# Second cross attention of a decoder: weights multiplied together ahead of the tokens

## The chip, the cores and the metric

One core of a Trainium2 chip runs the whole program. The metric is the device time in microseconds (us) of one launch. The engines are TensorE (PE in the profile, its weight loads PEld), VectorE (DVE), ScalarE (ACT), GpSimd (POOL) and SyncE (SP), which here only starts transfers. Each engine works through its own list of instructions in order and waits on semaphores.

## The reference

Sixteen sequences of 64 tokens and 128 features (1024 tokens) go through two decoder layers. Each sublayer is `x = x + f(layernorm(x))`: causal self attention, cross attention, a mixture of experts; then a linear recurrence, a second cross attention, a second mixture of experts with a search for each expert's top tokens. The change touches the second cross attention, with 8 heads of 64, a context of 64 tokens with 96 features for each sequence, and a mask over the context:

```python
q = (x @ W_q).reshape(b, n, HEADS, DIM_HEAD)          # W_q 128 x 512
k = (context @ W_k).reshape(b, j, HEADS, DIM_HEAD)    # W_k  96 x 512
v = (context @ W_v).reshape(b, j, HEADS, DIM_HEAD)    # W_v  96 x 512
sim = jnp.einsum('bihd,bjhd->bhij', q, k) * scale
sim = jnp.where(mask[:, None, None, :], sim, max_neg)
attn = jax.nn.softmax(sim, axis=-1)
out = jnp.einsum('bhij,bjhd->bihd', attn, v).reshape(b, n, INNER)
return out @ W_o + b_o                                # W_o 512 x 128
```

## The kernel before

All is in fp32. Tokens lie in 8 tiles of 128 (two sequences a tile), worked in two halves of 4 tiles; X is the residual, XN the normed tokens, XT those turned (features by tokens). A product on TensorE in fp32 shows as two records (two passes over its columns). PSUM has eight banks of 128 x 512 fp32. The order of the work on each engine is written out by hand, as a list of calls at the end of each engine's function.

The stages that the change and the prediction speak of, in order of time:

- **Start (0 to 27.6 us).** Projections of the first attention; queries, keys and values go out to DRAM and back to change their layout (`store`, `load` on SyncE). Meanwhile `context` turns the context tokens (CTXT), `mask_context` makes the masked copy CTXTM, `keys0`/`values0` serve the first cross attention, and `power` squares a matrix for the recurrence: TensorE and ScalarE take turns on it (L839, L1478). `widen_queries` (L1461 on ScalarE) is the last that the first attention's `scores(0)` (L771) waits for.
- **First attention (to 50.1).** VectorE's `row_max` and `subtract_max`, ScalarE's exponentials and copies, TensorE's products.
- **Between the attentions (50.1 to 72.7).** Outputs go through DRAM again. TensorE fills time with products that nothing reads (`keep_fed`, `keep_busy`: L786, L780), and with `keys_values1(0..7)`: keys (L682) and values (L685) of the second cross attention, which need the context alone. `cross0_q`, `cross0_scores` (L864) and VectorE's `cross0_sub` (L1959) are the first cross attention.
- **Mixture of experts and recurrence (to 144.1).** `keys_values1(8..11)` stand among the recurrence's `widen` and `read_out`.
- **Second cross attention (144.1 to 186).** `keys_values1(12..15)`, `transpose_xn(4, h)` (XT of each half), `queries1` (4 products of 512 columns a half, L982), then for each tile t: `scores1(t)` (mask product L1000, 16 head products L1008), VectorE's `subtract_max1` (L2050, L2053), ScalarE's `exponentials1`, VectorE's `probs1` (L2061, L2062), GpSimd's `weigh_probs` (L537), TensorE's `transpose_probs1` (L1018), ScalarE's `copy_probs1` (L1558), `weigh_values1` (L1032), ScalarE's `copy_values1` (two), `project_out` (4 products, L1045), VectorE's `add1` (L2067). Among them VectorE ends the recurrence's second half (`add_states(1, 0..3)`, L2036 and on), `ln_moments` and `ln_apply` for the norms; fillers (`keep_fed_late`, 15 products) stand between.
- **Second mixture (from 186).** It opens with `up1(0, 0, 0)` (L1060), behind `project_out(7)` in TensorE's list; the other half's norm waits for `add1(7)`.

## Time and profile before

| what | us |
|---|---|
| median of 3 runs (252.87 to 254.51) | 253.0 |
| span of the profiled execution, first to last instruction | 251.2 |
| TensorE busy in it | 235.4 |
| VectorE busy | 172.5 |
| ScalarE busy | 142.2 |
| GpSimd busy | 79.1 |

The profile has no time of its own for the execution beside the span; the median of the runs is 1.8 us above it, which is what lies around the span. Busy time counts overlapping instructions of an engine once; a matmul's record is longer than the time until the next one may start, so prices of products are taken from start to start. TensorE's clock is given as a share of 2.4 GHz.

### The profile page before, as it was taken

The page shows a single profiled execution, that of the slowest core. Times are in us where ns is not written, and L with a number is a line of the kernel's source. Part 1 is how long each engine was busy: PE and PEld are TensorE (multiplying, and loading weights), DVE is VectorE, ACT ScalarE, POOL GpSimd, SP SyncE. Part 2 cuts the span into 40 slices and gives each one's busy share as a digit, 9 for nine tenths or more (in the row PEclk, how much of TensorE's full clock was granted, in tenths as well). Part 3 has the DMA queues.
Part 4 walks back from the last instruction along what each step waited for, and adds up shares of the span by engine and source line. Part 5 has one row for each costly group of instructions (what it writes and reads, how often), then busy time and mean ns, then how long its engine had stood idle before and what let it go on. Part 6 is the DMA issues. An engine that isn't in the chain of part 4 may idle for free.

```text
span 251.2 us, 5580 instructions
## 1 busy us (share of the span) xinstructions
PE 235.4 (94%) x2036; PEld 158.7 (63%) x2041; DVE 172.5 (69%) x574; ACT 142.2 (57%) x297; POOL 79.1 (32%) x137
## 2 busy tenths in 40 slices
PE   8997899999899999999998899999798999999995
PEld 8546577765454666665664545497676576579765
DVE  5472899855958724644326999788645888778995
ACT  0756698953345759765764366665565635433360
POOL 4897910010110656438583131282410000000000
PEclk9999999999999999999999999999999999999999
DMA  4888960406900000000000000000000000000002
GB/s 135 177 194 244 305 168 3 133 36 159 271 2 0 3 3 0 1 0 3 0 1 3 0 1 3 0 5 3 4 0 4 0 0 0 3 1 0 3 0 84
DMA packets 22343, 12.23 MB, mean 49 GB/s; under 512 B 11320, under 2 KB 21309, under 8 KB 22317
## 3 DMA queue, kind: packets, MB, share of 16 engines
q1 hardware_dynamic: 21277, 11.53, 16.8%
q0 software_dynamic: 80, 0.20, 0.8%
q8 instruction: 16, 0.26, 0.5%
q10 hardware_dynamic: 960, 0.16, 0.4%
q14 instruction: 10, 0.08, 0.1%
HBM read 8.74 MB, written 3.15 MB: 47 GB/s over the span
## 4 chain that ended last, share of the span: by engine, by line
PE 48%; DVE 2%; ACT 2%; issue 1%; POOL 0%; DVEq 0%
PE bank L1060 11%; PE bank L1072 10%; PE bank L982 3%; PE bank L1045 3%; PE bank L943 2%; PE bank L963 2%; PE bank L1032 2%; PE bank L924 2%; PE bank L682 1%; PE bank L685 1%; PE bank L1018 1%; PE bank L911 1%; PE bank L1008 1%; PE bank L792 1%; PE bank L660 1%
## 5 line engine op out<-in xcount | busy, mean ns | idle before, releaser
L448 POOL TENSOR_TENSOR rs<-rs,halves 128x4 f32<-128x4 f32 x14 | 14.3, 1022 | 78.0 <-DVE rs L1841 62.1
L524 POOL TENSOR_TENSOR X<-X,att 128x128 f32<-128x128 f32 x72 | 30.6, 460 | 13.1 <-ACT att L1533 13.1
L1060 PE MATMUL bank<-XT,Wb 128*128 128x512 f32 x64 | 29.6, 597 | 0.0
L2001 DVE SCALAR_TENSOR_TENSOR att<-bank,cols,att 128x512 f32<-128x512 f32 x18 | 13.5, 749 | 22.6 <-ACT att L1522 16.6
L1072 PE MATMUL bank<-Wb,att 128*128 128x128 f32 x224 | 27.4, 278 | 0.0
L1072 PEld LDWEIGHTS bank<-Wb,att 128*128 128x128 f32 x224 | 25.9, 192 | 1.5 <-issue 0.8
L1573 ACT ACTIVATE att<-bank 128x512 f32<-128x512 f32 x32 | 18.0, 601 | 8.3 <-PE bank L1060 8.1
L1533 ACT ACTIVATE att<-bank,comb 128x128 f32<-128x128 f32 x72 | 20.2, 379 | 4.1 <-PE bank L943 3.8
L943 PEld LDWEIGHTS bank<-W2a,att 128*128 128x128 f32 x144 | 18.2, 191 | 6.2 <-issue 4.3
L1522 ACT ACTIVATE att<-bank,cols 128x512 f32<-128x512 f32 x18 | 12.6, 698 | 12.8 <-DVE att L2001 7.4
L1581 ACT ACTIVATE big<-bank 128x512 f32<-128x512 f32 x14 | 8.4, 597 | 18.9 <-PE bank L1072 18.9
L943 PE MATMUL bank<-W2a,att 128*128 128x128 f32 x144 | 18.9, 278 | 0.0
L911 PE MATMUL bank<-XT,W1a 128*128 128x512 f32 x36 | 18.3, 603 | 0.0
L924 PE MATMUL bank<-XT,W3a 128*128 128x512 f32 x36 | 18.2, 595 | 0.0
L1848 DVE TENSOR_SCALAR XN<-X,mv,rs 128x128 f32<-128x128 f32 x48 | 14.1, 356 | 5.2 <-POOL rs L448 4.9
L1060 PEld LDWEIGHTS bank<-XT,Wb 128*128 128x128 f32 x64 | 11.3, 191 | 10.0 <-issue 8.4
L2139 DVE SCALAR_TENSOR_TENSOR X<-big,rt,X 128x128 f32<-128x128 f32 x56 | 15.4, 347 | 0.8 <-ACT big L1581 0.5
L537 POOL TENSOR_TENSOR Es<-Es,sm 128x512 f32<-128x512 f32 x8 | 8.3, 1043 | 15.0 <-DVE sm L2062 14.9
L1400 ACT ACTIVATE XT<-bank 128x512 f32<-128x512 f32 x12 | 7.2, 603 | 8.3 <-PE bank L660 8.3
L1936 DVE TENSOR_REDUCE mx<-bank 128x8 f32<-128x512 f32 x16 | 10.4, 684 | 2.1 <-PE bank L771 2.1
L1826 DVE BATCH_NORM_STATS2 stats<-X 128x6 f32<-128x128 f32 x48 | 10.4, 280 | 1.8 <-DMA X<-in_x 1.6
L660 PE MATMUL bank<-ident,XN 128*128 128x128 f32 x48 | 9.6, 296 | 1.3 <-ACT QKVT L1543 0.7
(233 smaller groups left out, 476.8 us busy)
## 6 DMA issues: line engine op xcount, KB each, us to landing
o_scratch<-big SPq DMA_DIRECT2D x2, 512.0 KB, 2.8
Wb<-in_L_ffn_W SPq DMA_DIRECT2D x1, 1024.0 KB, 5.5
Wb<-in_L_ffn_W SPq DMA_DIRECT2D x8, 128.0 KB, 5.2
X<-in_x SPq DMA_DIRECT2D x2, 256.0 KB, 3.1
k_scratch<-QKVT SPq DMA_DIRECT2D x1, 512.0 KB, 4.1
q_scratch<-QKVT SPq DMA_DIRECT2D x1, 512.0 KB, 5.0
Wb<-k_scratch SPq DMA_DIRECT2D x1, 512.0 KB, 4.9
v_scratch<-QKVT SPq DMA_DIRECT2D x1, 512.0 KB, 6.7
```

The costliest lines, as they stand in the source:

```text
L448: nc.gpsimd.tensor_tensor(rs[:, 0, cut], rs[:, 1, cut], halves[:, :], ALU.pow).then_inc(l_root[h], 1)
L524: nc.gpsimd.tensor_tensor(X[:, h * HT + t, :], X[:, h * HT + t, :], part0[:, i % 2, t, :], ALU.add).then_inc(f_acc, 1)
L911: mm(bank[i % 2][:, :], W1a[:, e, :], XT[:, half(h)], start=True, stop=True).then_inc(f_h1, 1)
L924: mm(bank[2 + i % 2][:, :], W3a[:, e, :], XT[:, half(h)], start=True, stop=True).then_inc(f_h3, 1)
L943: last = mm(bank[4 + i % 2][:, t * P:(t + 1) * P], hid0[:, i % 2, t * P:(t + 1) * P], W2a[:, e, :], start=not shared, stop=True, skip_grou ...
L1060: mm(bank[i % 4][:, :], W1b[:, e, f * P:(f + 1) * P], XT[:, half(h)], start=True, stop=True).then_inc(m_up, 1)
L1072: last = mm(bank[4 + h][:, t * P:(t + 1) * P], hid[:, e % 2, f, tile], W2b[:, e, f, :], start=(f == 0), stop=(f == F1 - 1))
L1533: AF(part0[:, i % 2, t, :], bank[4 + i % 2][:, t * P:(t + 1) * P], ACT.Copy, scale=comb[:, tt, e:e + 1]).then_inc(f_part, 1)
L1573: AF(hid[:, e % 2, f, half(h)], bank[i % 4][:, :], ACT.Gelu).then_inc(m_gelu, 1)
L1848: V.tensor_scalar(XN[:, t, :], X[:, t, :], mv[:, t, 0:1], rs[:, 0, t:t + 1], ALU.subtract, ALU.mult).then_inc(xn_ready[h], 1)
L2001: V.scalar_tensor_tensor(hid0[:, i % 2, :], bank[2 + i % 2][:, :], cols[:, 14 + e:15 + e], sil0[:, :], ALU.add, ALU.mult).then_inc(f_h, 1)
L2139: last = V.scalar_tensor_tensor(X[:, t, :], ys[:, e, t, :], rt[:, 9, t, e:e + 1], X[:, t, :], ALU.mult, ALU.add)
```

## The change

For each head g, `W_q[g] W_k[g]^T` (128 x 96) takes the place of separate query and key weights: two TensorE steps, `fold_keys_turned` (8 tiles turned) and `fold_keys` (8 products), at the start. `context1(0..15)` multiplies this with the masked context: 16 products of 512 columns in place of 8 for keys and 8 for queries. Scores are then one product of a sequence's 64 tokens (XT as the stationary side, 64 columns of the array) with 512 columns (8 heads by 64 context tokens). In the same way `W_v[g] W_o[g]` (96 x 128) is made in `fold_values_turned` and `fold_values`, `context1(16..31)` multiplies it with the context, a sequence at a time (two products that write 64 partitions each and stream 512 columns), and `project_out` takes probabilities straight to outputs: 8 products a tile that write 64 partitions each. `queries1`, `weigh_values1`, `copy_values1` and all fillers of the two later places go. `add1` takes two tiles at once. The load of W_q moves on SyncE's queue to right behind W_v, ahead of the first `store`. All lists are rewritten around this.

```diff
+            sp.dma_start(Wq1[:, :], w["L1_xattn_W_q"]).then_inc(ld_q1, 16)
...
+            def fold_keys_turned():
+                pe.wait_ge(ld_x0, 80)
+                pe.wait_ge(ld_q1, 16)
+                pe.wait_ge(v_copied, 2)
+                for hp in range(NHP):
+                    nc.tensor.transpose(bank[4][:, hp * DC:(hp + 1) * DC], Wk1[:, hp * P:(hp + 1) * P], ident[0:DC, 0:DC])
+                for hp in range(NHP):
+                    last = nc.tensor.transpose(bank[7][:, hp * P:(hp + 1) * P], Wq1[:, hp * P:(hp + 1) * P], ident[:, :])
+                last.then_inc(fold_psum, 1)
+
+            def fold_keys():
+                pe.wait_ge(fold_ready, 2)
+                pe.wait_ge(prep_act, 3)
+                for hp in range(NHP):
+                    for h2 in range(2):
+                        rows = slice(h2 * DH1, (h2 + 1) * DH1)
+                        last = mm(bank[h2][0:DC, hp * P:(hp + 1) * P], WkT[rows, hp, :], WqT[rows, hp, :],
+                                  start=True, stop=True)
...
+            def context1(j):
...
+                b = KV_BANK[j]
+                if j < 2 * H1:
+                    h, g = j // H1, j % H1
+                    last = mm(bank[b][:, :], WKQ[g % 2][:, g // 2 * P:(g // 2 + 1) * P], CTXTM[:, half(h)],
+                              start=True, stop=True)
                 else:
+                    n = j - 2 * H1
+                    for h2 in range(2):
+                        last = mm(bank[b][h2 * S:(h2 + 1) * S, :], CTXT[:, n * S:(n + 1) * S], WVO[h2],
+                                  start=True, stop=True)
...
             def scores1(t):
...
+                for b2 in range(2):
+                    rows, first = slice(b2 * S, (b2 + 1) * S), t * P + b2 * S
+                    mm(bank[t % 3][rows, :], onesb[rows, 0:S], per_col(maskrow[rows, first:first + S], H1),
+                       start=True, stop=False, skip_group_check=True)
+                for b2 in range(2):
+                    rows, first = slice(b2 * S, (b2 + 1) * S), t * P + b2 * S
+                    last = mm(bank[t % 3][rows, :], XT[:, first:first + S], K1F[:, :, first:first + S],
+                              start=False, stop=True, skip_group_check=True)
                 last.then_inc(c_scores, 1)
...
+            def project_out(t):
                 pe.wait_ge(c_trc, t + 1)
+                pe.wait_ge(kv_ready, kv_done(2 * H1 + 2 * t + 1))
...
                 for hp in range(NHP):
                     for b2 in range(2):
+                        last = mm(bank[OUT_BANK[t // 2 % 2]][b2 * S:(b2 + 1) * S, t % 2 * D:(t % 2 + 1) * D],
+                                  PTs[:, t % 2, hp * P + b2 * S:hp * P + (b2 + 1) * S],
+                                  V1F[:, 2 * t + b2, hp * D:(hp + 1) * D],
+                                  start=(hp == 0), stop=(hp == NHP - 1), skip_group_check=True)
                 last.then_inc(c_wo, 1)
```

The new lists, where the prediction speaks of them (`ctx` is `context1`, `S` `scores1`, `T` `transpose_probs1`, `P` `project_out`):

```
TensorE, start: ssm_operands, fold_keys_turned, keys0(0), keys0(1), fold_keys, values0(0), power(1), power(2),
  values0(1), ctx(0), power(3), power(4), power(5), scores(0)
TensorE, between: transpose_probs(12), (13), ctx(1), weigh_values(6), sums_by_token(0), outputs_by_token(0),
  transpose_probs(14), (15), ctx(2), weigh_values(7), ctx(3), ctx(4), ctx(5), transpose_xn(1, 0, 7), ctx(6), cross0_q(0),
  fold_values_turned, cross0_scores(0), ctx(7), outputs_by_token(1), sums_by_token(1), fold_values(0), cross0_transpose(0)
TensorE, second cross attention: read_out(1), ctx(16) to ctx(19), transpose_xn(4, 0, 3), ctx(20), S(0), S(1), ctx(21),
  S(2), ctx(22), ctx(23), ctx(24), T(0), ctx(25), P(0), ctx(26), ctx(27), S(3), ctx(28), T(1), ctx(29),
  transpose_xn(4, 1, 4), P(1), S(4), T(2), ctx(30), S(5), P(2), ctx(31), T(3), P(3), S(6), T(4), S(7), P(4), T(5), P(5),
  T(6), P(6), transpose_xn(5, 0, 4), T(7), P(7), up1(0, 0, 0)
ScalarE, its end: copy_probs1(6), copy_xt(5, 0, 4), copy_probs1(7), gelu(0, 0, 0)
VectorE, start: project(1), mask_copy, fold_keys_turned, mask_context, fold_keys, widen_keys(2), widen_keys(3), ctx(0),
  widen_queries, cross0_v, row_max(0)
VectorE, second cross attention: states_apply(1), subtract_max1(0), add_states(1, 0), add_states(1, 1), probs1(0),
  subtract_max1(1), add_states(1, 2), add_states(1, 3), ln_moments(4, 1), subtract_max1(2), probs1(1), ln_apply(4, 1),
  subtract_max1(3), probs1(2), probs1(3), add1(0), subtract_max1(4), subtract_max1(5), probs1(4), add1(1),
  ln_moments(5, 0), subtract_max1(6), probs1(5), subtract_max1(7), ln_apply(5, 0), probs1(6), probs1(7), add1(2), add1(3)
```

Between the attentions, `fold_values` and `context1` stand where `keys_values1(0..7)` and the fillers stood, and `context1(12..15)` stand where `keys_values1(8..11)` stood. ScalarE copies all results of `context1` but 0, 4 and 6, which VectorE copies.

## Rows read from the trace of the kernel before

**Rows 1.** Stages: length; busy PE, PEld, DVE, ACT, POOL (us); clock; DMA share, GB/s.

```profile
0.00:27.60 27.60, 23.80 (x126) 17.51 (x128) 13.25 (x39) 13.56 (x28) 21.06 (x40) 1.00 0.80 200
...
50.10:72.70 22.60, 20.80 (x165) 11.44 (x155) 15.07 (x53) 9.68 (x18) 3.10 (x3) 1.00 0.46 130
...
144.10:186.00 41.90, 39.21 (x691) 26.98 (x692) 32.47 (x101) 26.17 (x52) 14.80 (x14) 1.00 0.01 2
```

**Rows 2.** The chain that ended last: start us, us, what, records.

```profile
117.75 1.78 PE bank L943 x16
...
152.61 0.65 PE bank L792 x3
...
175.33 1.05 POOL Es L537
```

**Rows 3.** Timeline, second cross attention: start, busy us, engine, line [idle before <-releaser].

```profile
144.08 1.02 PE L682 MATMUL bank<-maskf,Wk 96*128 96x512 f32 x2
...
144.94 1.02 PE L685 MATMUL bank<-Wv,CTXT 96*128 96x512 f32 x2
...
167.22 0.66 PE L1018 MATMUL bank<-ident,Es 128*128 128x128 f32 x4
...
167.71 1.06 PE L1045 MATMUL bank<-Wo,V 128*128 128x128 f32 x8
...
168.70 0.69 PE L1032 MATMUL bank<-PTs,big 64*64 64x64 f32 x32
...
177.12 0.60 ACT L1558 ACTIVATE PTs<-bank 128x512 f32<-128x512 f32 x1 [0.48 <-PE bank L1018]
...
185.84 1.88 PE L1060 MATMUL bank<-XT,Wb 128*128 128x512 f32 x4
```

**Rows 4.** Timeline of TensorE: products that use halves of the array.

```profile
26.41 1.13 PE L771 MATMUL bank<-big,Wb 64*128 64x256 f32 x8
27.35 0.41 PE L762 MATMUL bank<-causal,perm 64*128 64x512 bf16 x2
...
73.70 0.73 PE L864 MATMUL bank<-K0T,QKVT 128*64 128x64 f32 x16
74.37 1.06 PE L890 MATMUL bank<-cols,XT 128*128 128x8 f32 x8
```

**Rows 5.** Timeline, the start, up to the first attention's scores.

```profile
16.78 1.96 PE L727 MATMUL bank<-CTXT,Wk 96*128 96x512 f32 x4 [0.52 <-issue]
...
20.00 0.71 PE L839 MATMUL bank<-Apow 128*128 128x128 f32 x4 [0.38 <-ACT Apow L1442]
...
21.19 0.94 PE L839 MATMUL bank<-Apow 128*128 128x128 f32 x6 [0.47 <-ACT Apow L1478]
...
25.55 0.71 ACT L1461 ACTIVATE Wb<-V,evens 128x512 f32<-128x512 f32 x1
...
27.55 0.69 DVE L1936 TENSOR_REDUCE mx<-bank 128x8 f32<-128x512 f32 x1 [1.01 <-PE bank L771]
```

**Rows 6.** Timeline, between the attentions.

```profile
61.22 0.42 DVE L1959 TENSOR_REDUCE sm<-bank 128x4 f32<-128x256 f32 x1 [1.77 <-PE bank L864]
```

**Rows 7.** Timeline of VectorE in the second cross attention.

```profile
149.99 0.43 DVE L2036 TENSOR_SCALAR QKVT<-XN 128x512 f32<-128x512 f32 x1
...
153.35 0.87 DVE L1826 BATCH_NORM_STATS2 stats<-X 128x6 f32<-128x128 f32 x4
...
154.75 0.68 DVE L2050 TENSOR_REDUCE sm<-bank 128x8 f32<-128x512 f32 x1
...
156.07 1.11 DVE L1848 TENSOR_SCALAR XN<-X,mv,rs 128x128 f32<-128x128 f32 x4
157.10 0.68 DVE L2061 TENSOR_REDUCE sm<-Es 128x8 f32<-128x512 f32 x1
...
157.93 0.64 DVE L2050 TENSOR_REDUCE sm<-bank 128x8 f32<-128x512 f32 x1
...
180.39 0.20 DVE L2062 RECIPROCAL sm<-sm 128x8 f32<-128x8 f32 x1
```

More of the change, by code:

```diff
@@ L352, in decoder_kernel, with kv_done @@
         SHIFTS = (((1, A1T), (2, A2T), (3, A3T)), ((4, A4T), (8, A8T), (12, A12T)), ((16, A16T), (32, A32T), (48, A48T)))
-        def kv_bank(j):
-            return (0, 1, 3)[j % 3] if j < 8 else j % 4
+        KV_BANK = (4, 1, 3, 1, 0, 2, 3, 1, 3, 2, 0, 1) + (0, 1, 2, 3, 4, 5, 0, 1) + (4, 5) * 6
+        KV_DVE = (0, 4, 6)
+        def kv_done(j):
+            return sum(1 for i in range(j + 1) if i not in KV_DVE)
+        OUT_BANK = (7, 3)
         def early(tile):
@@ new lines, in fold_keys, with fold_values_turned @@
+            def fold_keys():
[6 more added lines that the diff above has]
+                                  start=True, stop=True)
+                last.then_inc(fold_psum, 1)
+            def fold_values_turned():
+                pe.wait_ge(a_trc, NU)
+                for hp in range(NHP):
+                    last = nc.tensor.transpose(bank[4][:, hp * DC:(hp + 1) * DC], Wv1[:, hp * P:(hp + 1) * P],
+                                               ident[0:DC, 0:DC])
+                last.then_inc(vo_psum, 1)
@@ new lines, in fold_values @@
+            def fold_values(part):
+                if part == 0:
+                    pe.wait_ge(vo_ready, 1)
+                    pe.wait_ge(ld_rows, 80)
+                    pe.wait_ge(kv_dve, 2)
+                for hp in range(2 * part, 2 * part + 2):
+                    for h2 in range(2):
+                        rows = slice(h2 * DH1, (h2 + 1) * DH1)
+                        last = mm(bank[4 - 4 * h2][0:DC, hp * P:(hp + 1) * P], WvT[rows, hp, :], Wo1[rows, hp, :],
+                                  start=True, stop=True)
+                last.then_inc(vo_psum, 1)
@@ L677, in keys_values1 @@
[L677 to L685 removed]
+                if j in (2, 5):
+                    pe.wait_ge(a_sub, NU)
@@ L1002, in scores1 @@
[L1002 to L1010 removed]
+                    pe.wait_ge(mask_ready, 3)
@@ L1130, in _ @@
             values0(1)
+            context1(0)
             power(3)
@@ L1288, in _ @@
             scores1(2)
-            transpose_xn(4, 1, 6)
-            keep_fed_late(3)
-            queries1(1, 0)
+            context1(22)
+            context1(23)
+            context1(24)
             transpose_probs1(0)
-            queries1(1, 1)
-            queries1(1, 2)
-            queries1(1, 3)
+            context1(25)
+            project_out(0)
+            context1(26)
+            context1(27)
             scores1(3)
-            weigh_values1(0)
+            context1(28)
+            transpose_probs1(1)
@@ L1650, in _ @@
             values_out(6)
+            context1(1)
             copy_probs(14)
@@ L2158, in _ @@
             project(1)
+            mask_copy()
+            fold_keys_turned()
             mask_context()
+            fold_keys()
             widen_keys(2)
             widen_keys(3)
+            context1(0)
             widen_queries()
@@ L2200, in _ @@
             ln_apply(1, 0)
-            values1(1)
-            values1(3)
+            context1(4)
+            context1(6)
             cross0_sub(0)
@@ L2263, in _ @@
             states_apply(1)
+            subtract_max1(0)
             add_states(1, 0)
             add_states(1, 1)
+            probs1(0)
+            subtract_max1(1)
             add_states(1, 2)
@@ L2268, in _ @@
             ln_moments(4, 1)
-            subtract_max1(0)
-            ln_apply(4, 1)
-            probs1(0)
-            subtract_max1(1)
             subtract_max1(2)
             probs1(1)
+            ln_apply(4, 1)
+            subtract_max1(3)
             probs1(2)
-            subtract_max1(3)
+            probs1(3)
+            add1(0)
             subtract_max1(4)
-            add1(0)
-            probs1(3)
+            subtract_max1(5)
+            probs1(4)
             add1(1)
-            probs1(4)
-            subtract_max1(5)
+            ln_moments(5, 0)
+            subtract_max1(6)
+            probs1(5)
+            subtract_max1(7)
+            ln_apply(5, 0)
+            probs1(6)
+            probs1(7)
             add1(2)
-            subtract_max1(6)
             add1(3)
-            probs1(5)
-            probs1(6)
-            subtract_max1(7)
-            add1(4)
-            ln_moments(5, 0)
-            probs1(7)
-            add1(5)
-            ln_apply(5, 0)
-            add1(6)
-            add1(7)
             ln_moments(5, 1)
```

412 lines of the change are left out of this document (186 added, 226 removed).

## The prediction

> **What bounds the kernel now.** I read the page first (TensorE is busiest by far), then the busy times by stage, the chain that ended last, and timelines of the stages that the change touches. The stage table [rows 1] says where TensorE has room: 3.8 us idle of 27.6 at the start, 1.8 of 22.6 between the attentions, 2.7 of 41.9 in the second cross attention, at clock 1.00 in all three. So work added to TensorE soon shows. The chain [rows 2] runs mostly on TensorE, but late in the second cross attention it passes through GpSimd too (1.05 us for a tile's probabilities).
>
> At the start TensorE is busy and yet not the last to end: it and ScalarE take turns on the squarings, TensorE waiting 0.38 and 0.47 us for the first two copies; ScalarE's `widen_queries` (25.55) stands behind `power(4)`'s copy in its list, and VectorE's first row maximum (27.55) waits 1.01 us for the scores that need it [rows 5]. From there VectorE paces the first attention, so that what delays 27.55 delays everything.
>
> In the second cross attention VectorE starts `add_states(1, 0)` at 149.99, the first `subtract_max1` only at 154.75, and ends the last `probs1` at 180.6 [rows 7]; `up1(0, 0, 0)` starts at 185.84 [rows 3], 5.2 us later, for weighting, turning, copying, two products and the copy between. The first scores come late because XT, four query products and their copies stand ahead of them.
>
> **Prices.** One product of 512 columns, two passes: 0.86 (144.08 to 144.94). Four turned tiles: 0.49 (167.22 to 167.71) [rows 3]. Products of 128 columns: 1.78 for 16 passes, 0.22 each [rows 2]. A change of the array's tiling: eight such passes followed by 64 x 64 tiles take 0.99 (167.71 to 168.70) [rows 3], against 0.89: 0.10.
>
> Products that use half of the columns and stream 512 are not in the trace. One end: the two halves run side by side, 0.86 a pair. Other end: one after the other, 1.72. Near rows [rows 4]: row halves with 256 columns, 8 passes in 0.94, where one after the other they would need 1.72; column halves with 64 columns, 16 passes in 0.67, of which 0.10 is the change behind them, where at the same pace by column they would need 0.86 one by one and 0.43 side by side. The long ones overlap fully, the short ones lose about 0.14 once a group. I take 0.86 a pair, 0.89 for a `project_out` (8 x 0.22, two at a time).
>
> **The start: +1.2 us.** New on TensorE ahead of the first scores: 8 turned tiles 1.0; 8 fold products in row halves, 0.9 and two changes, 1.1; `context1(0)` 0.86: 3.0 us. Idle spots ahead of `power(3)` take 0.52 + 0.38 + 0.47 = 1.4 of it [rows 5]; about 0.3 more, an estimate, goes where `power(3)`'s result lay ready while ScalarE widened keys. Waits behind it take none: those steps only take turns and move as a whole. Left 1.2; the bounds are 0 (all hidden) and 3.0 (nothing hidden). VectorE's four fold copies, its context copy and `mask_copy` lie in waits for transfers, at no cost; without that cover they would be 3.4 (five at about 0.68, as a pass over 512 elements in [rows 7]), about the upper bound. The moved load goes out ahead of the first `store`, which waits for ScalarE's copies of the keys; 256 KB more ahead of it I put at 0, at most 1.3 us by the stage's 200 GB/s [rows 1].
>
> **Between the attentions: -0.5.** Ahead of the first cross attention's scores ten fillers go (0.65 for three [rows 2], 2.1 in all); two more contexts and a turning of W_v come (1.7 + 0.5). TensorE's work is the same, but what stood ahead of `outputs_by_token(0)` shrinks: five fillers (1.1) for one context. That is 0.2 and a change or two, and it reaches the maximum at 61.22, which waited 1.77 us for TensorE [rows 6]; the other fillers stood where the scores wait for ScalarE, and leaving them lets `cross0_q` start a little earlier. Bounds: -1.1 (five fillers, the context hidden) and +0.9 (a context more on the path). The fold of W_v and W_o runs while VectorE normalizes.
>
> **The second cross attention: +1.7.** `context1(12..15)` replace like for like, so TensorE gets there as before, at 144.08. Its list up to `project_out(3)`: 16 contexts 13.8; two turnings of XN 1.0; six scores at 0.21 (mask, one pass in bf16 like a filler's, 0.65 for three [rows 2]) + 0.10 + 0.86 = 1.17, 7.0; four turnings of probabilities 2.0; four `project_out` 3.6: 27.4. Nineteen changes of tiling outside the scores: 1.9. One wait, for the copy of tile 3's probabilities (0.60 [rows 3] and the way there): 0.8. In all 30.0, ending at 174.1. VectorE is not last until then. The first scores are through at 150.6 (four contexts 3.4, turning 0.5, a context 0.9, scores 1.2, four changes 0.4, landing 0.15); from there VectorE's list needs 18.3 us to `add1(1)`, which waits for `project_out(3)`: six `subtract_max1` 7.9, five `probs1` 4.2, `add_states(1)` 3.4 (149.99 to 153.35), `ln_moments` 1.4, `ln_apply` 1.0, `add1(0)` 0.4 [rows 6, 7]. That is 168.9.
>
> From 174.1 VectorE's list decides, by [rows 7]: landing 0.15, `add1(1)` 0.42 (128 x 256 elements as in [rows 6]), `ln_moments` 1.40 (153.35 to 154.75), `subtract_max1(6)` 1.32 (154.75 to 156.07), `probs1(5)` 0.83 (157.10 to 157.93), `subtract_max1(7)` 1.32, `ln_apply` 1.03, `probs1(6)` 0.83: 7.3, at 181.4. Then, each behind the other: GpSimd 1.1 [rows 2], turning tile 6 0.5, copy 0.8, `project_out(6)` 0.9, turning XN 0.6, turning tile 7 0.5, two copies 0.9 (XT stands ahead of tile 7's probabilities on ScalarE), `project_out(7)` 0.9: 6.2. `up1` at 187.6 against 185.84: +1.7. `add1(3)`, the second half's norm and the search behind it move by as much.
>
> What is won, scores four microseconds sooner and two copies a tile fewer, goes into scores of 1.17 each, which now stream all 512 columns for each sequence, and into eleven contexts between the first scores and `project_out(3)`. The bounds of this term: -0.8 if changes cost nothing, +24 if no halves overlap (26 pairs at 0.86).
>
> One page of the Trainium skill speaks against the change: TensorEngine Tiling (Array Packing), section Tiling Modes, says under Key Properties that changing the tiling mode drains TensorE. It gives no price; by the 0.10 of the rows the new list pays that 25 times up to `project_out(3)`, six of them inside the scores; without it the list would be 2.5 us shorter.
>
> **Sum.** +1.2 - 0.5 + 1.7 = +2.4. The span 251.2 becomes 253.6; with the 1.8 us around it that stands against the median, 255.4.
>
> **Rivals.**
> - *A. Changes of tiling are hidden* (not slower). The products ahead of a change and behind it follow on each other without a gap, as the other weights are loaded by then: 2.5 off TensorE's list, the term becomes -0.8, total -0.1: 252.9. It decides if gaps at changes are under 0.03. For it: a product of 512 columns lasts long enough to hide a load, and the row measured is one of 128 columns; against it: 0.99 against 0.89 [rows 2, 3].
> - *B. Long halves overlap in part.* If they lose a third, as the 64-column ones (0.57 for 0.43) [rows 4], 26 pairs cost 0.28 more each: +7.4, 262.8; with no overlap 22.4 above the forecast, 278. Against it: the 256-column row halves. The Trainium skill's page TensorE: Matmul & The Clock Gate, section Part 3: Packing small matmuls, has three column tiles of 512 columns at 2.38 times one, not 3 (no row here shows that length); by that a pair would be an estimated 1.08 and the time 261.
> - *C. VectorE alone sets the end* (faster). If TensorE is 5 us shorter than summed (a `project_out(3)` by 168.9), VectorE goes through: 168.9 + 7.1 is the end of `probs1(6)`, 176.0, 6.2 more is 182.2: -3.6; with -0.5 and +1.2, -2.9: 250.1. For it: scores start four microseconds sooner; against it: 27.4 us of products.
> - *D. The clock falls.* Fillers are gone, and from 174 TensorE idles a third of the time. At 1.2 GHz the 3 us of products on the path from 181.4 and the first of the mixture double: +3 to +6 more, about 259.5. Against it: 1.00 in every stage [rows 1], with gaps in the old one too.
>
> **Chances.** The forecast 0.51, own range 253.6 to 257.2; A 0.20; B 0.12; C 0.12; D 0.05. One per cent, 2.5 us, is about what a measurement can tell from no change. The forecast lies just inside: 0.28 within, 0.23 slower. A gives 0.16 within, 0.04 faster (with the start hidden too). Faster: 0.12 + 0.04 = 0.16. Within: 0.44. Slower: 0.23 + 0.12 + 0.05 = 0.40. The range 249.6 to 258.5 takes in A, C and the forecast with its start bounds (0 to 3.0), and leaves out B and most of D, 0.16 in all.
>
> **What would show it.** First row maximum at 28.7 (27.55 before). The first `subtract_max1` at about 151, plus the shift of 0.7. A pair of long halves 0.86 from start to start; 0.1 at each change. TensorE without idle from there to about 174 plus shift, then idling, with VectorE's list without gaps. The forecast is wrong if VectorE shows no waits for scores between 165 and 175 (C), if start to start of a `context1(16..)` is over 1.0 (B), or if the clock row leaves 1.00 (D).

## The result: slower, by twice the forecast

| | median us | executions | ratio to before (95%) |
|---|---|---|---|
| before | 253.69 | 4 (252.87 to 254.51) | |
| changed | 257.58 | 4 (257.40 to 258.55) | 1.018 (1.0147 to 1.0212) |
| before, again | 252.94 | 17 (252.81 to 254.22) | |
| changed, again | 258.06 | 5 (257.76 to 258.67) | 1.0192 (1.0173 to 1.0211) |

I go by the second pair, which has more executions: 5.1 us, 1.9%, where 2.4 were forecast. The time is inside the wide range (249.6 to 258.5) and outside the forecast's own (253.6 to 257.2), and "within 1%", which had most of the chance (0.44), did not happen.

The second cross attention of the changed kernel as a stage, from the first context behind `read_out(1)` to `up1` (columns as in [rows 1]: length, busy PE, PEld, DVE, ACT, POOL, clock, DMA share and GB/s):

```profile
146.50:191.40 44.90, 39.98 (x286) 18.15 (x285) 33.39 (x97) 23.89 (x40) 14.87 (x14) 1.00 0.00 1
```

TensorE's busy time in this stage grew by 0.8 us (39.21 to 39.98) and the stage by 3.0 (41.9 to 44.9): 2.2 us of what was lost is waiting, and 4.1 of the stage's 4.9 us of it stand at its end. The 39.21 before hold 15 fillers, an estimated 3.2 us at 0.65 for three [rows 2]; so the work that is needed grew by about 4 us, and 3.2 of that took the fillers' place. The clock is 1.00 in this stage and in the two that the change touches ahead of it.

The start: TensorE by time, and VectorE's first row maximum (start, busy, [idle before <- what ended it]):

```profile
19.10 1.12 PE L688 MATMUL bank<-PTs 64*96 64x128 f32 x16
...
22.23 0.94 PE L895 MATMUL bank<-Apow 128*128 128x128 f32 x6 [0.47 <-ACT Apow L1506]
...
25.84 0.94 PE L895 MATMUL bank<-Apow 128*128 128x128 f32 x6 [0.47 <-ACT Apow L1506]
27.35 0.49 PE L895 MATMUL bank<-Apow 128*128 128x128 f32 x2 [0.58 <-ACT Apow L1506]
...
29.19 1.29 DVE L1965 TENSOR_REDUCE mx<-bank 128x8 f32<-128x512 f32 x2 [1.95 <-PE bank L845]
```

The row maximum is 1.64 later than in [rows 5]. The fold's products (L688) stand ahead of the squarings (L895), and the waits for ScalarE's copies ahead of three squarings are still there, unfilled. Between the attentions (timeline of TensorE and VectorE):

```profile
52.95 0.65 PE L887 MATMUL bank<-ident,big 16*128 16x16 f32 x4 [0.74 <-DMA big<-o_scratch]
...
63.29 0.42 DVE L1988 TENSOR_REDUCE sm<-bank 128x4 f32<-128x256 f32 x1 [1.77 <-PE bank L920]
```

The maximum of [rows 6] is 2.07 later, 0.43 on top of the start's 1.64. The timeline of TensorE in the second cross attention:

```profile
146.56 0.64 PE L758 MATMUL bank<-Wv,CTXT 96*64 96x512 f32 x1
...
147.47 0.59 PE L758 MATMUL bank<-Wv,CTXT 96*64 96x512 f32 x1
147.48 0.59 PE L758 MATMUL bank<-V,CTXT 96*64 96x512 f32 x1
...
148.33 0.59 PE L758 MATMUL bank<-Wv,CTXT 96*64 96x512 f32 x1
...
151.75 0.40 PE L1046 MATMUL bank<-maskrow,onesb 64*64 64x512 bf16 x2
152.08 1.08 PE L1050 MATMUL bank<-big,XT 128*64 128x512 f32 x4
153.09 0.40 PE L1046 MATMUL bank<-maskrow,onesb 64*64 64x512 bf16 x2
...
165.91 0.66 PE L1059 MATMUL bank<-ident,Es 128*128 128x128 f32 x4 [0.17 <-POOL Es L543]
...
176.48 1.09 PE L1072 MATMUL bank<-big,PTs 128*64 128x128 f32 x16 [0.69 <-ACT PTs L1582]
...
182.96 0.66 PE L1059 MATMUL bank<-ident,Es 128*128 128x128 f32 x4 [1.25 <-POOL Es L543]
...
190.30 1.09 PE L1072 MATMUL bank<-big,PTs 128*64 128x128 f32 x16 [0.74 <-ACT PTs L1582]
191.32 1.13 PE L1088 MATMUL bank<-XT,Wb 128*128 128x512 f32 x2
```

The two halves of a context (L758) start 0.01 apart, and the next context follows 0.86 behind (147.47 to 148.33). One tile's scores take 1.34 (151.75 to 153.09). TensorE then waits 0.17 ahead of tile 1's turning, 0.69 ahead of `project_out(3)`, and 4.1 in five waits between 181.7 and `up1` (1.25, 0.69, 0.70, 0.69 and 0.74, of which the first and the last are shown), which comes 5.48 later than in [rows 3]. From `read_out(1)` (143.22 before, 145.61 after) to `up1` are 45.71 us against 42.62: **+3.1** for this stage. The timeline of VectorE shows it waiting for TensorE ahead of `subtract_max1(5)` and `add1(1)`:

```profile
173.51 0.69 DVE L2079 TENSOR_REDUCE sm<-bank 128x8 f32<-128x512 f32 x1 [1.52 <-PE bank L1050]
...
177.69 0.42 DVE L2096 TENSOR_TENSOR X<-bank,X 128x256 f32<-128x256 f32 x1 [1.93 <-PE bank L1072]
```

The chain of waits (start, duration, what), though, runs on VectorE up to 164.7 and joins TensorE at 165.91, behind GpSimd:

```profile
158.66 1.69 DVE QKVT L2071
...
164.81 1.06 POOL Es L543
```

L2071, the predicated copy of `add_states(1, 2)`, took 0.74 before. So there were two readings of this stage, TensorE's list or VectorE's, and the experiments begin there.

### The profile page after: what moved, and what is told of

It reads as the page before. It is cut to its first block, busy times and chain, and to the rows that moved or that the text cites. A ratio compares the mean times of both kernels' runs of the same rounds, so it can differ in the third digit from the quotient of the medians.

```text
span 256.8 us, 4822 instructions
## 1 busy us (share of the span) xinstructions
PE 240.0 (93%) x1671; PEld 152.9 (60%) x1671; DVE 176.3 (69%) x575; ACT 142.5 (56%) x291; POOL 79.5 (31%) x137
## 4 chain that ended last, share of the span: by engine, by line
PE 42%; DVE 7%; ACT 2%; issue 1%; POOL 1%; DVEq 0%
PE bank L1088 11%; PE bank L1098 10%; PE bank L758 3%; PE bank L1001 2%; PE bank L1072 2%; PE bank L1021 2%; PE bank L982 2%; PE bank L1050 2%; PE bank L753 1%; PE bank L969 1%; DVE sm L2079 1%; PE bank L668 1%; PE bank L1059 1%; DVE Es L2082 1%; DVE sm L2089 1%
## 5 line engine op out<-in xcount | busy, mean ns | idle before, releaser
L1471 ACT ACTIVATE big<-bank 128x512 f32<-128x512 f32 x29 | 16.9, 601 | 10.3 <-PE bank L758 8.4
L1561 ACT ACTIVATE att<-bank,comb 128x128 f32<-128x128 f32 x72 | 20.3, 381 | 4.0 <-PE bank L1001 4.0
L1597 ACT ACTIVATE big<-bank 128x512 f32<-128x512 f32 x14 | 8.4, 597 | 18.9 <-PE bank L1098 18.9
L1865 DVE TENSOR_SCALAR XN<-X,mv,rs 128x128 f32<-128x128 f32 x48 | 14.8, 370 | 4.6 <-POOL rs L454 4.4
L758 PE MATMUL bank<-Wv,CTXT 96*64 96x512 f32 x32 | 15.7, 602 | 0.0
L758 PE MATMUL bank<-V,CTXT 96*64 96x512 f32 x32 | 15.7, 602 | 0.0
```

The lines of the kernel that those rows point to most:

```text
L758: last = mm(bank[b][h2 * S:(h2 + 1) * S, :], CTXT[:, n * S:(n + 1) * S], WVO[h2], start=True, stop=True)
L1471: AF(dst, bank[KV_BANK[j]][:, :], ACT.Copy).then_inc(kv_ready, 1)
L1561: AF(part0[:, i % 2, t, :], bank[4 + i % 2][:, t * P:(t + 1) * P], ACT.Copy, scale=comb[:, tt, e:e + 1]).then_inc(f_part, 1)
L1865: V.tensor_scalar(XN[:, t, :], X[:, t, :], mv[:, t, 0:1], rs[:, 0, t:t + 1], ALU.subtract, ALU.mult).then_inc(xn_ready[h], 1)
```

## The experiments

Each was timed beside the kernel before on the same chip; the changed kernel is 258.06. The ratio is that of the means. "Stage" is the time from `read_out(1)` to `up1` in the profiled execution (45.71), which leaves out what happened ahead of it.

| kernel | median us | ratio (95%) | first row max | stage |
|---|---|---|---|---|
| changed, again | 258.06 | 1.0192 (1.0173 to 1.0211) | 29.22 | 45.71 |
| bias_first | 258.75 | 1.0223 (1.0190 to 1.0256) | 29.18 | 45.46 |
| mask_wide | 257.36 | 1.0179 (1.0151 to 1.0207) | 29.15 | 44.91 |
| wide_bias | 256.81 | 1.0137 (1.0117 to 1.0157) | 29.32 | 44.32 |
| start_spread | 257.26 | 1.0171 (1.0141 to 1.0202) | 28.63 | 45.71 |
| no_fold | 257.70 | 1.0183 (1.0151 to 1.0216) | 28.29 | 47.83 |
| before_nofill | 255.46 | 1.0068 (1.0043 to 1.0094) | 27.42 | 42.59 |
| tail_early | 257.65 | 1.0186 (1.0160 to 1.0213) | 29.19 | |
| late_norm | 257.34 | 1.0168 (1.0155 to 1.0181) | 29.24 | 44.80 |
| all_late | 254.76 | 1.0073 (1.0048 to 1.0098) | 28.40 | 42.96 |
| ctx_late | 257.37 | 1.0156 (1.0136 to 1.0176) | 29.13 | 45.56 |
| ctx_late_fed | 256.91 | 1.0150 (1.0137 to 1.0163) | 29.14 | 44.44 |
| best | 254.44 | 1.0054 (1.0035 to 1.0072) | 28.44 | 43.61 |
| best2 | 252.02 | 0.9975 (0.9949 to 1.0001) | 28.44 | 39.55 |
| best3 | 251.45 | 0.9931 (0.9912 to 0.9950) | 28.54 | 39.55 |

**Both kernels once more.** 

> The changed kernel once more, untouched, for a second profile. Its profiled execution above was its slowest (span 256.8), that of the kernel before its fastest (251.2), so 5.6 us between the two profiles stand against 3.9 us between the medians. If the rest is spread between executions, this profile has a span of 255 to 256, and the part that shrinks is where transfers are waited for (the sums by token at 52.95, the outputs by token at 64.60), while the stages that TensorE sets (from 146.6 to 179.5) keep their lengths within 0.1. If the 5.6 are the change, the span is 256.8 again.

> The kernel before once more, untouched, for a second profile. If its first profile was on the fast side, the span is 251.5 to 253 and the marks that move are those behind transfers (first row maximum 27.55, sums by token 50.77, outputs by token 61.77); if not, 251.2 and the same marks within 0.1.

The spans were 256.9 and 251.0, so the difference is the change, less what varies: both profiles of the changed kernel show the slowest execution of their group, 0.6 and 1.0 above its median. The sums by token start 23.8 and 23.9 us behind the first row maximum in them, and 23.3 in the profiles of the next two runs, where the same wait for the transfer is 0.24 and 0.26 instead of 0.74 and 0.93. These 0.5 to 0.7 us belong to the execution.

**Who sets the second cross attention.** GpSimd's list:

```diff
-weigh_probs(0)
 add_bias(0)
+weigh_probs(0)
 root(5, 1)
```

> The changed kernel with GpSimd's add_bias(0) ahead of weigh_probs(0), so that it no longer runs beside the predicated copy of add_states(1, 2), which took 1.76 us there against 0.73 before. Theory that TensorE sets the end of the second cross attention (it waits 0.17 in all before the turning of tile 1 at 165.9, and 0.69 after): the predicated copy goes back to 0.7, VectorE is 1.0 us earlier behind it, and the time falls by 0.2 or less. Rival, by the chain of waits, which runs on VectorE from 153.2 to 164.7: the whole 1.0 us comes off the time.

The mask product of `scores1`:

```diff
-mm(bank[t % 3][rows, :], onesb[rows, 0:S], per_col(maskrow[rows, first:first + S], H1), ...
+mm(bank[t % 3][rows, :], onesb[:, 0:S], per_col(maskrow[:, first:first + S], H1), ...
```

> The changed kernel with the mask product of scores1 over all 128 rows instead of one half of the rows for each sequence (the masked value is halved so that the sum over the rows stays): it then has the tiling of the product behind it, 128 rows by 64 columns. Theory that a change of tiling is what makes a tile's scores take 1.34 us (0.33 from mask to main product, 1.01 from there on) and not 1.07: 0.21 and 0.86 where a context or project_out stands beside them, six tiles ahead of project_out(3), and the time falls by 1.2 to 1.6 us. Rival, that the switch from bf16 to fp32 or the wide product itself costs the 0.27: the steps stay 0.33 and 1.01 and the time stays.

> Both edits at once: the mask product over 128 rows, and add_bias(0) ahead of weigh_probs(0). With the mask product alone TensorE waited 0.82 us ahead of the turning of tile 1, for GpSimd's weighting, which waited for probs1(1), which stood behind the predicated copy of 1.76 us. Theory that this wait is the hold-up between GpSimd and VectorE, hidden before because TensorE was the later one: now that TensorE's list is shorter, moving add_bias brings 0.7 where alone it brought 0.2; wait ahead of tile 1 under 0.2, from read_out(1) to up1 44.1 to 44.3 us (44.91 with the mask product alone, 45.71 in the changed kernel), time 256.2 to 256.7. Rival, that VectorE's own list is the limit there whatever GpSimd does: wait 0.7 to 0.8 again, 44.9, time as with the mask product alone.

The timeline of VectorE in bias_first, then that of TensorE in mask_wide and in wide_bias:

```profile
157.91 0.73 DVE L2071 COPY_PREDICATED QKVT<-QKVT,XN 128x512 f32<-128x512 int32 x1
```

```profile
150.81 0.39 PE L1046 MATMUL bank<-maskrow,onesb 128*64 128x512 bf16 x2
151.03 1.03 PE L1050 MATMUL bank<-big,XT 128*64 128x512 f32 x4
151.89 0.39 PE L1046 MATMUL bank<-maskrow,onesb 128*64 128x512 bf16 x2
...
164.82 0.66 PE L1059 MATMUL bank<-ident,Es 128*128 128x128 f32 x4 [0.82 <-POOL Es L543]
```

```profile
164.39 0.66 PE L1059 MATMUL bank<-ident,Es 128*128 128x128 f32 x4
```

Moving the bias gave VectorE its 1.0 us back and the stage 0.25: the chain's VectorE stretch was not the limit, TensorE was 0.17 behind it all along. (The median even rose: three of the six executions had a mean granted clock of 0.987 and took 2 us longer than the other three, which took 257.6 to 257.9; more on that below.) With the mask product in the tiling of its neighbour the steps fell from 0.33 and 1.01 to 0.22 and 0.86: a change of tiling costs 0.11 to 0.15. But only 0.8 came through, since TensorE now waited 0.82 for tile 1's probabilities. With both edits that wait was gone and the stage was 1.39 shorter, more than the 0.25 and 0.80 apart. Two limits stood within 0.2 us of each other, and either edit alone ran into the other one. This rests on the stages; the times, which also hold what varies ahead of the stage, do not show it (the medians of the executions at full clock are 0.4, 1.1 and 1.4 below 258.06).

**The start.** TensorE's list:

```diff
 keys0(1)
-fold_keys()
 values0(0)
 power(1)
+fold_keys()
 power(2)
 values0(1)
-context1(0)
 power(3)
+context1(0)
 power(4)
```

> The changed kernel with two steps of TensorE's list at the start moved: fold_keys from ahead of values0(0) to behind power(1), context1(0) from ahead of power(3) to behind it. Nothing is left out. Theory that the start costs 1.64 us because TensorE still waits for ScalarE's copies ahead of power(2), power(4) and power(5) (0.47, 0.47 and 0.58) while the fold's work stands elsewhere: placed in two of these waits it hides 0.9 to 1.3 us more, the first row maximum comes at 27.9 to 28.3 (29.2 in the changed kernel, 27.5 before), and the time falls by as much. Rival, that the transfer of the queries or VectorE's copies of the fold set the first scores: first row maximum not before 28.8, time within 0.3 of the changed kernel.

> The changed kernel without the key fold at the start: eight turned tiles, eight products and four copies on VectorE are left out, and the contexts take the weights as loaded; context1(0) stays where it is. It shows what the start's term of the sum costs to the end. Theory that TensorE's order at the start sets the first scores and that only the waits of 0.52, 0.38 and 0.26 us take new work: with 0.87 us left (context1(0)) the first row maximum comes at 27.6 to 27.9 (29.2 with the fold, 27.5 before), and the time falls by 1.3 to 1.6, all of it kept to the end. Rival, that a later wait gives the start's loss back (the transfer of the first half's outputs, exposed by 0.2 to 0.7 ahead of the sums by token): the first row maximum moves and the time falls by less than 0.8.

The timeline of TensorE in start_spread:

```profile
20.58 0.71 PE L895 MATMUL bank<-Apow 128*128 128x128 f32 x4 [0.38 <-ACT Apow L1462]
21.22 1.12 PE L688 MATMUL bank<-PTs 64*96 64x128 f32 x16
22.27 0.94 PE L895 MATMUL bank<-Apow 128*128 128x128 f32 x6
...
24.38 1.02 PE L753 MATMUL bank<-maskf,Wk 96*128 96x512 f32 x2
25.27 0.94 PE L895 MATMUL bank<-Apow 128*128 128x128 f32 x6
```

The two waits of 0.47 are filled, but the 0.38 ahead of `power(1)`, which the fold had covered, is back. The row maximum came 0.6 earlier, half of what I expected, and the time fell by 0.8. Without the fold (no_fold leaves it out and works with the weights as loaded) it came 0.9 earlier, not 1.3 to 1.6: what is left, 0.7, is `context1(0)`. In three of its six executions, the profiled one among them, the clock fell (0.987) and they took 258.8. The other three took 256.6, 1.4 less than the changed kernel: the start's loss is kept to the end. That is 0.5 more than the row maximum shows; it may be the varying wait of the sums by token, which was not there in no_fold's profile.

**Fillers.** The kernel before, without its `keep_fed`, `keep_busy` and `keep_fed_late` calls.

> The kernel before without any of its filler products (15 products of ones between the attentions and 15 in the recurrence and behind), which the change leaves out as well; they compute nothing that is used. The prediction's step: the way to the maximum at 61.22 gets shorter, time 0.2 to 1.0 lower. Theory from the trace of after: the sums by token (50.77) wait for the transfer of the first half's outputs, which the fillers only covered, so 61.22 and 61.77 stay within 0.2 and the time too. Rival: TensorE's granted clock falls under 0.99 without them, and the time is 1 us higher or more.

Its timeline of TensorE, and two stretches (columns as in [rows 1]):

```profile
60.55 0.75 PE L849 MATMUL bank<-ident,OT 128*128 128x128 f32 x4
...
64.33 1.97 PE L881 MATMUL bank<-V,QKVT 64*64 64x128 f32 x16 [0.47 <-ACT QKVT L1496]
```

```profile
50.10:64.00 13.90, 10.95 (x110) 6.69 (x99) 8.42 (x25) 5.71 (x12) 1.05 (x1) 0.93 0.43 134
64.00:72.70 8.70, 8.37 (x24) 4.23 (x25) 6.66 (x29) 2.07 (x4) 2.05 (x2) 0.52 0.48 123
```

Both the step and the rival happened. The way is shorter (maximum at 60.66 instead of 61.22, outputs of the second half at 60.55 instead of 61.77; 0.13 of that was there at the first row maximum), and the sums by token did not wait for their transfer in this execution. Then the granted clock falls, `cross0_values` takes 1.97 instead of 1.09, and the kernel loses 2.4 us by the median. All twelve executions were below full clock (0.967 to 0.993) and took 252.9 to 258.4. The changed kernel has the contexts in the fillers' places: it keeps the clock, and it does not get the shorter way.

**The end of the stage.** Two reorderings behind `project_out(5)`. tail_early brings the experts' first products forward; late_norm takes the first half's norm out of VectorE's way (VectorE's part of the edit):

```diff
 probs1(4)
+probs1(5)
 add1(1)
-ln_moments(5, 0)
 subtract_max1(6)
-probs1(5)
 subtract_max1(7)
-ln_apply(5, 0)
 probs1(6)
 probs1(7)
+ln_moments(5, 0)
 add1(2)
+ln_apply(5, 0)
 add1(3)
```

> The changed kernel with another order from project_out(5) on: XN's first half is turned ahead of tile 6's probabilities, the first two up1 stand in the waits for the copies of tiles 6 and 7, tile 7's probabilities are turned right behind project_out(6), and the second expert's up1 of the first half come ahead of the turning of the second half; the list behind keeps its work between two counts. Nothing is left out. Theory that from 181.7 to 191.3 TensorE idles 4.1 us (1.25, 0.69, 0.70, 0.69, 0.74) with work at hand that only its order holds back, and that TensorE sets the end from there: the time falls by 1.7 to 2.5 us. Rival, that VectorE's search and what follows it set the end: under 0.5.

> The changed kernel with another order on VectorE behind probs1(4): probs1(5) ahead of add1(1), and the first half's norm (ln_moments(5, 0), ln_apply(5, 0)) behind probs1(7) instead of in between; GpSimd's root of it behind the last weighting, the turning of XN behind project_out(7). Nothing is left out. Theory: from 177.7 VectorE's list sets the end, and 2.5 us of norm stand in it ahead of the last two tiles' probabilities, while what ends last is the way over add1(3), the second half's norm and the search. add1(3) then comes at 188.5 to 189.0 (191.5 in the changed kernel) and the time falls by 1.6 to 2.8. Rival: TensorE's expert products set the end; up1 waits longer for XT, and the time falls by less than 0.5 or rises.

The chain of tail_early at the last count (start, duration, what), then the timeline of VectorE and TensorE in late_norm:

```profile
231.97 0.10 PE bank L1130
232.09 0.23 DVE cnt L2156
```

```profile
188.69 0.42 DVE L2096 TENSOR_TENSOR X<-bank,X 128x256 f32<-128x256 f32 x1 [1.22 <-PE bank L1072]
189.84 1.98 PE L1088 MATMUL bank<-XT,Wb 128*128 128x512 f32 x4 [0.69 <-ACT XT L1420]
```

tail_early gained 0.4, as its rival said: the last count starts 87.0 us behind `read_out(1)`, 86.9 in the changed kernel, so the search ends no earlier for the products done ahead, and from the last count (231.97) the chain runs on VectorE, which waits for the search, not for the products. late_norm brought `add1(3)` 2.25 earlier and `up1` 0.91, counted from `read_out(1)`, and the time fell by 0.7 instead of 1.6 to 2.8: there the chain runs on the products to the end. Neither edit alone brings what it frees, so both ways have to come earlier.

**Four edits together** (mask_wide, bias_first, start_spread, late_norm). 

> The changed kernel with the four edits together: the mask product over 128 rows, add_bias(0) ahead of weigh_probs(0), the fold spread over the waits of the start, and the norm behind the last tiles. If they add up: 1.25 (the first two, measured together), 0.8 (the third) and 1.6 to 2.8 off 258.06, 253.2 to 254.4, which is level with the kernel before or up to 1.4 above it. If the norm's edit is worth nothing: 255.5 to 256.5.

254.76: 3.3 us off the changed kernel, just above the expected interval, where the parts add up to 1.25 + 0.8 + 0.7 = 2.75.

**The contexts ahead of `project_out(3)`.** `context1(27..31)` moved back in TensorE's and ScalarE's lists, the last three into the waits behind `project_out(4)`.

> The changed kernel with the contexts of the value side for tiles 5 to 7 (context1(27) to context1(31)) moved back in TensorE's and ScalarE's lists, three of them behind project_out(3), into the waits for copies of tiles 5 and 6; only project_out of their own tile needs them. Nothing is left out. Theory that sixteen contexts, 13.8 us, ahead of project_out(3) are what makes the second cross attention 3.1 us longer, and that TensorE sets project_out(3): it comes 1.0 to 2.0 us earlier (176.5 in the changed kernel; TensorE now waits up to 2 us for tile 1's probabilities), the moved contexts cost nothing in waits of 0.7 and 1.25, and the time falls by 1.0 to 1.8. Rival, that VectorE's list sets project_out(3) as well: under 0.5.

> The run with the contexts moved back, with eight filler products (one pass in bf16 each, 1.7 us, on a free bank, used by nothing) in TensorE's wait of 1.90 us ahead of the turning of tile 1. In that run the passes behind the wait took twice their time (turning 1.07 us, project_out 1.88), at a granted clock of 0.79 from 166 to 172. Theory that the wait lets the clock fall: with the fillers the turning takes 0.66 and project_out 1.05 again, the clock is 1.00 in every stage and in all executions, and the time falls by 0.7 to 1.3 against 257.4. Rival, that the clock falls by chance wherever TensorE is: some executions at 0.993 again and 257.0 or more.

> The four edits of the last run together (mask product over 128 rows, add_bias(0) first, fold spread over the waits of the start, norm behind the last tiles) and the contexts moved back as in the run beside it. If TensorE's list up to project_out(3) still sets the pace there, 1.0 to 2.2 us come off the 254.8 of the four edits, 252.6 to 253.8, level with the kernel before or just under it. If VectorE does by now, 254.3 to 254.8.

TensorE's timeline in ctx_late and its stretch from 166 to 172 (columns as in [rows 1]), then the same two views of ctx_late_fed:

```profile
164.97 1.07 PE L1059 MATMUL bank<-ident,Es 128*128 128x128 f32 x4 [1.90 <-POOL Es L543]
...
166.82 1.88 PE L1072 MATMUL bank<-big,PTs 128*64 128x128 f32 x16
```

```profile
166.00:172.00 6.00, 6.00 (x41) 3.43 (x41) 4.17 (x9) 2.77 (x5) 3.31 (x3) 0.79 0.00 0
```

```profile
165.91 0.66 PE L1063 MATMUL bank<-ident,Es 128*128 128x128 f32 x4
...
167.25 1.09 PE L1076 MATMUL bank<-big,PTs 128*64 128x128 f32 x16 [0.25 <-ACT PTs L1587]
```

```profile
166.00:172.00 6.00, 5.66 (x48) 3.17 (x50) 5.15 (x12) 2.94 (x5) 3.27 (x3) 1.00 0.00 0
```

Tile 1's turning starts 20.3 us behind `read_out(1)` in the changed kernel and in both of these: that point is VectorE's and GpSimd's. The time TensorE saves ahead of it turns into the wait, and behind the wait the clock was 0.79. With the wait filled it stayed at 1.00 in all four executions, and the stage is 1.27 shorter than the changed kernel's; the time fell less than I expected, 0.5 below ctx_late. By the times no more than the falls is won: two of ctx_late's five executions kept the full clock and took 256.4 and 256.7. best had such a wait (1.52) and the same clock (0.79) in its profile. Its four executions at 0.999 or more took 253.9 to 254.6, 0.6 below all_late's at full clock by the medians, so the fall ate only part of the 1.0 to 2.2 that I expected.

**The order, once more.** best2 has all the work of the change, the edits of mask_wide, bias_first and start_spread, and these lists behind `scores1(3)` (ScalarE's copies and GpSimd's root follow them), with `transpose_xn(5, 1)` ahead of `down1(0, 0)`; best3 is the same with `transpose_xn(5, 1)` behind `down1(0, 0)`, as in the changed kernel:

```
TensorE: scores1(3) context1(26, 27, 28) | transpose_probs1(1) transpose_xn(4, 1) project_out(1) | scores1(4)
  transpose_probs1(2) scores1(5) project_out(2) | transpose_probs1(3) context1(29) project_out(3) | scores1(6)
  transpose_probs1(4) scores1(7) project_out(4) | transpose_probs1(5) context1(30) project_out(5) |
  transpose_probs1(6) context1(31) project_out(6) | transpose_probs1(7) transpose_xn(5, 0) project_out(7)
VectorE: probs1(4) probs1(5) add1(1) subtract_max1(6) subtract_max1(7) probs1(6) ln_moments(5, 0) probs1(7)
  ln_apply(5, 0) add1(2) add1(3)
```

> The changed kernel with the mask product over 128 rows, add_bias(0) first and the fold spread over the start, and a list behind scores1(3) rearranged by what the runs showed: context1(26) to (28) stand ahead of tile 1's probabilities, where VectorE sets the pace and the wait lets the clock fall; context1(29) to (31) stand in the waits for the copies of tiles 3, 5 and 6; VectorE takes ln_moments(5, 0) between the sums of tiles 6 and 7 and ln_apply(5, 0) behind them; XN's first half is turned in the wait for tile 7's copy, and the second half ahead of down1(0, 0). Nothing is left out. Theory that the change costs by its order in the lists, not by its work: against 254.8 (four edits) 1.7 us of contexts come off the list ahead of project_out(3), and 1.0 to 1.6 of waits behind it: 251.6 to 253.0, as fast as the kernel before (253.0) or 1 us faster. Rival, that its products, 4.6 us more of busy TensorE than before, are the loss: not under 253.8.

> The rearranged kernel with one step put back: the second half of XN is turned behind down1(0, 0) again. In the rearranged run TensorE waited 0.98 us ahead of that turning, whose four passes then took 1.01 us against 0.60, and four of its twelve executions had a granted clock of 0.987 or 0.993 and were 1.4 to 3 us longer. Theory that this wait lets the clock fall: put back, the turning takes 0.6, all executions are at 0.998 or more, and the median falls from 252.0 to 251.4 to 251.9, faster than the kernel before by more than its interval. Rival, that the falls are elsewhere: some executions at 0.993 again, median 252 or more.

The second cross attention of best3 as a stage, and TensorE at `up1` and at the turning of the second half:

```profile
145.70:184.30 38.60, 37.78 (x285) 18.66 (x284) 33.98 (x96) 23.31 (x40) 15.69 (x14) 1.00 0.00 1
```

```profile
184.32 1.98 PE L1088 MATMUL bank<-XT,Wb 128*128 128x512 f32 x4
...
188.88 0.60 PE L668 MATMUL bank<-ident,XN 128*128 128x128 f32 x4
```

The stage is 38.6 us long against 44.9 in the changed kernel, and TensorE waits 0.8 in it against 4.9. best2 had four of twelve executions at 0.987 or 0.993 of the clock; with its wait of 0.98 filled all six of best3 were at 1.0. That this wait let the clock fall is not shown: six executions are few, and in best2's profile the clock is 1.00 behind the wait (186 to 194), so that the 1.01 us of the turning there are not the clock's. At 251.45 best3 is 0.7% faster than the kernel before and 2.6% faster than the changed one.

## Why the prediction was wrong

The sum closes: 1.64 at the start, 0.43 between the attentions, 0.32 from there to `read_out(1)`, where nothing was forecast, and 3.09 in the second cross attention make the 5.48 us by which `up1` is late. That the time lies inside the wide range bears out nothing of the working: it is beyond the forecast's own range, and no term came out shorter than forecast.

- **Start, +1.2; measured +1.6.** The step that failed is "Idle spots ahead of `power(3)` take 0.52 + 0.38 + 0.47". The first two were taken. The 0.47 ahead of `power(2)` was not, because nothing new stood between `power(1)` and `power(2)`: a wait takes only the work that the list puts into it. start_spread shows it by putting work there. In all the waits took 0.52, 0.38 and 0.26 (the one ahead of `power(4)` went from 0.73 to 0.47) where 1.7 was put; the forecast's own terms leave 1.3, not 1.2. That the start's loss goes on to the end was right (no_fold).
- **Between, -0.5; measured +0.4 and +0.6** in the two profiles of the changed kernel, about 0 in those of bias_first and mask_wide. I let the missing fillers shorten the way. Without anything in their places they do, by 0.56 to 1.2 (before_nofill), but then the clock falls. With contexts in their places TensorE is ready for the sums by token 0.2 earlier (23.0 us behind the first row maximum for 23.2) and then waits for the transfer, 0.24 to 0.93 in these four profiles. The fillers had covered 0.2 of that at most; why the transfer came in time at 22.9 in before_nofill and no_fold and not here is not shown. The cost of an edit was put at less than nothing without asking what would be late next.
- **Second cross attention, +1.7; measured +3.1.** The reading, TensorE's list up to `project_out(3)` and VectorE's list behind, was right, and it was right against the chain of waits. Behind `project_out(3)` the steps fit: 7.35 us to the last sums that count (7.3 said), 6.4 from there to `up1` (6.2). The step that failed is the list, a mis-sized term: 31.0 us (146.56 to 177.57) for 30.0. A pair of long halves costs 0.86 as put. The price of a change of tiling is the error: 0.11 to 0.15 (mask_wide) instead of 0.10, 25 times. Without the list's waits (0.86), contexts (13.76), turnings (2.94), scores at 1.07 and `project_out` at 0.89, 3.5 us of the list are left where I had 2.5, which is 0.14 a change. The one row it came from followed products of 128 columns; the scores stream 512, but that this is the reason is not shown.
- **Rival A** had the changes of tiling hidden. The traces refute it: a tile's scores take 1.34 with two changes and 1.08 without. The Trainium skill, TensorEngine Tiling (Array Packing), Tiling Modes, says that a change of mode drains TensorE. The traces agree in so far as each change costs time.
- **Rivals B and C.** The halves overlap fully (two passes of both halves take 0.86, 147.47 to 148.33). VectorE waits for TensorE 1.52 at 173.5 and 1.93 at 177.7: it does not set `project_out(3)`.
- **Rival D, chance 0.05.** The clock stayed at 1.00 in every profile of the changed kernel. It was closer than I gave it: ten of the thirteen kernels built from the changed one had at least one execution at a mean clock of 0.993 or less. The kernel before has such a fall too, in one of 17 (254.22, 0.992).
- **What no step asked.** The sum took the new lists as given. best3 has all its products (the mask's over more rows) and is 6.6 us faster: the stage is 1.4 shorter by the edits of wide_bias and 4.8 (44.32 to 39.55) by the order behind `scores1(3)`, and the start about 0.7 (the three add up to 6.9). The loss was less the cost of the folded weights than their order: all sixteen contexts ahead of `project_out(3)`, with 4.1 us of waits behind it. How much of the 4.8 is the contexts' places and how much VectorE's order was not measured apart. How far the kernel before would gain from such an ordering of its own was not tried.

## What to carry to other kernels

When work moves, look for the waits that stay: work that stands ahead of a chain of turns delays it whole, the same work inside its waits costs less. Where two engines run within a few tenths of each other, an edit that relieves one shows little; test them together before giving either up. A filler taken out is not free time: a transfer can set the next step, and a wait opened on TensorE can cost its clock.

## What the runs showed of the hardware

**GpSimd holds VectorE up.** The timeline of both in the changed kernel:

```profile
157.46 1.04 POOL L543 TENSOR_TENSOR Es<-Es,sm 128x512 f32<-128x512 f32 x1 [7.21 <-DVE sm L2090]
158.46 1.27 POOL L538 TENSOR_TENSOR X<-X,bo 128x512 f32<-128x512 f32 x1
...
157.97 0.69 DVE L2082 TENSOR_TENSOR Es<-bank,sm 128x512 f32<-128x512 f32 x1
158.57 1.76 DVE L2071 COPY_PREDICATED QKVT<-QKVT,XN 128x512 f32<-128x512 int32 x1
...
164.65 1.80 DVE L1865 TENSOR_SCALAR XN<-X,mv,rs 128x128 f32<-128x128 f32 x4
```

The predicated copy started 0.11 behind `add_bias(0)` and ended 0.60 behind its end; without the overlap it takes 0.73. `ln_apply(4, 1)` lost 0.7 the same way to the weighting at 164.81 (1.10 without). The subtraction from PSUM at 157.97 ran beside a weighting at its usual 0.69. The Trainium skill, SBUF — State Buffer, Who interferes with whom, has VectorE and GpSimd share a pair of ports that the one that comes first holds for its whole instruction, and exempts VectorE's instructions with at most one input in SBUF, outside its two-port modes. The traces agree: the copy and the norm, which were held up, read SBUF alone, and the subtraction has one input in PSUM and one in SBUF.

**The clock.** In ctx_late, behind a wait of 1.90 us, four turned tiles took 1.07 instead of 0.66 and a `project_out` 1.88 instead of 1.09, at a granted clock of 0.57 (165 to 169), near the lower of its two levels (1.2 GHz instead of 2.4). In no_fold it fell behind waits of 1.24 and 0.69 us (TensorE's timeline, then the stretch):

```profile
180.94 0.66 PE L1061 MATMUL bank<-ident,Es 128*128 128x128 f32 x4 [1.24 <-POOL Es L543]
182.28 1.63 PE L1074 MATMUL bank<-big,PTs 128*64 128x128 f32 x16 [0.69 <-ACT PTs L1582]
```

```profile
180.00:194.00 14.00, 10.84 (x76) 8.00 (x76) 5.86 (x21) 5.36 (x8) 3.31 (x4) 0.76 0.00 1
```

The changed kernel has the same waits (1.25 and 0.69) and kept its clock in all nine executions, and three of no_fold's six were at 1.0. So waits of that length do not decide it alone; what else does stays open here. In the kernels built from the changed one an execution with such a fall was 0.4 to 3.3 us longer than the median of the same kernel's executions at full clock.
